# A graph network on one core: six ticks of the background stream move from the first phase to the last

## The chip, the core and the metric

The kernel runs on one core of a Trainium2 chip. The metric is the device time of one execution in microseconds (us), from three executions; the median counts. Lower is better.

## The reference, cut to what matters

```python
h = relu(layernorm(x));  x = x + L0(h, edges)    # 4 graph layers: mean over the edges, two 128x128 products, ELU
h = relu(layernorm(x));  x = x + L1(h, edges)    # 3 GCN steps of 32 features, self loops, sigmoid
h = relu(layernorm(x));  x = x + L2(h, edges)    # edge MLP of 256 features, mean over the edges, node MLP
h = relu(layernorm(x));  x = x + L3(h, edges)    # 10 hops: h = 0.9 * norm * sum(norm * h[src]) + 0.1 * h0
```

There are 50,000 nodes of 128 float32 features and 12,500 edges, sorted by destination. At most one node in four has an incoming edge. For every other node the sums over edges are zero, so that its row goes through the four modules with no neighbour at all.

## The kernel before

**Two kinds of work.** The edges are padded to 12,800 slots in 25 chunks of 512 (four tiles of 128). The graph work goes over these chunks: a node with incoming edges is treated at the last slot of its run of edges. Beside it runs the *stream*: it treats rows as if they had no edges, 512 rows a job. Its first 25 jobs (`SOURCES`) are *source jobs*: they gather the source node of each slot, and store the state of that node after every layer (the taps w0 to w10) into the second half of the tables from which the graph work gathers. The other 98 jobs take all 50,000 nodes in order and write the output; rows of nodes with edges are overwritten at the very end by the graph's result, with 98 scatters.

**Stages and ticks.** A job passes five stages: A (norm, layers 0 and 1), B (layers 2 and 3), C (norm, GCN), D (norm, node MLP), E (norm, the 0.1 factor, output). In tick k stage S works on job k - LAG[S], with lags 0, 1, 3, 5 and 7 (L289). So 123 jobs take 130 ticks, and the four norms of a tick share one small chain (`L_ag`, `L_ve`, `L_rs`, `L_nm`). In a phase that holds source jobs of stage A the inverse root `L_rs` is one power on GpSimd (L527), otherwise a square root on ScalarE with a reciprocal on VectorE.

**Five phases.** Each phase ends with a barrier and holds its graph work and a fixed number of ticks, `TICKS = [32, 20, 15, 1, 62]`.
- `prelude` (L946): counts, then walks 98 tiles to place every slot (the *walk*: VectorE L1209 and L1217, TensorE L1104 to L1111, ScalarE L1145), with 98 gathers (L1057) and 98 scatters (L1066) on GpSimd; then a serial piece, then 25 averaging matrices and comparisons on VectorE (the *means*, L1306 and L1316).
- `layer_passes` (L1415): one pass that normalises 25 chunks (gathers `gx`, ring `sxn` of SN tiles, freed by the transposes `t0`), and four layers of 25 chunks. A layer after the first gathers taps w1, w2 or w3.
- `gcn_passes` and `edge_pass`: these read taps w4 to w7.
- `hop_passes` (L2223): ten passes of 25 chunks. A chunk is four gathers on GpSimd (L2270, ring of six buffers), four transposes on TensorE (`tv`), a scan on VectorE (`run`, L2318), four transposes back (`tx`), four mixes on VectorE (`row`, L2331) and a store by SyncE. The first gather of a pass waits for all stores of the pass before. The closing scatters (L2280) wait for the stream's last store (L492). The stream does nothing on GpSimd here. The hops read taps w8, w9 and w10.

**The order.** `Graph.order` (L217) is a planner that runs before the kernel is built. Each step has an engine, a cost, the steps that it waits for and a due time; whenever a planned engine is free, of the steps that are ready it takes the one with the earliest due time. The result is a fixed list for every engine, and each engine runs its list in order, with a semaphore wait where a step needs another engine. In the first phase, tile t of the walk is due at 45 + 4.13 t and the means from 470 to 600. The stream's due times are spread evenly over the phase's planned length (L805):

```python
return (k - ticks.start) * total / max(1, len(ticks)) + stage + lead
```

with total 600 and lead -20 in the first phase, 1410 and 6 in the hops. The stage adds 0 to 6.

**What the change touches.** `Stream.__init__` (L315) makes semaphores and tiles for the taps, only where stage A has source jobs. `tap_free` (L351) makes a copy to a tap's tile wait for the stores of earlier ticks. `stream_sync` (L482) issues the tap stores, `stream_scalar` (L608) the copies `A_k1` to `E_k9`. Whether a stage works on a source job in a tick, and so has taps or the output steps `E_o` and `E_store`, is decided tick by tick in `stream_graph` (L371).

## Time and profile before

| | us |
|---|---|
| median of three executions | 4052.75 |
| lowest, highest | 4045.76, 4053.01 |
| the profiled execution | 4053.3 |
| span in its trace, first to last instruction | 4051.5 |

| engine | busy us | share of the span |
|---|---|---|
| TensorE, matmuls | 3145.7 | 78% |
| VectorE | 2938.6 | 73% |
| ScalarE | 2540.5 | 63% |
| GpSimd | 2507.0 | 62% |

Busy time leaves out waits, and also the time in which an engine's sequencer issues an instruction. In a group of instructions, the number behind "x" is the count; behind the first bar stand the busy time in us and the mean duration of one in ns; behind the second bar stands the time that the engine was idle just before them, split by what ended it. PE is TensorE, DVE VectorE, ACT ScalarE, POOL GpSimd.

### The profile page before, as it was taken

Reading aid. Unit: us, or ns where it says so; the run is one execution under the profiler, and the core shown is the slowest. Engines: PE = TensorE matmul, PEld = TensorE weight load, DVE = VectorE, ACT = ScalarE, POOL = GpSimd, SP = SyncE. Lnnn points to the kernel's source line nnn. Section 1 sums busy time; section 2 is a strip of 40 time slices with the busy share of each in tenths; the row PEclk is TensorE's granted clock in tenths of the full one; section 3 lists DMA queues with packets and bytes.
Section 4 is the critical chain, followed back from the end, with each engine's and each line's share of the span. In section 5 each row is a group of like instructions: output and inputs, shape, how many; then the busy total and the mean of one; then the engine's idle time right before and its main releaser. Section 6 shows DMA issues by size and latency. Waiting matters only on the chain. (4 is left out here: it accounts for less than half of the span.)

```text
span 4051.5 us, 53955 instructions
## 1 busy us (share of the span) xinstructions
PE 3145.7 (78%) x14556; PEld 1876.2 (46%) x14556; DVE 2938.6 (73%) x9351; ACT 2540.5 (63%) x5183; POOL 2507.0 (62%) x2398
## 2 busy tenths in 40 slices
PE   4788887668999987788749997777878787878730
PEld 1455554334555564455524443454444454455420
DVE  6777777966776776787764445888888888888850
ACT  1577776698777755677724444577767766667510
POOL 2687652287676685677633313676676667667676
PEclk9899998889999997899879998899999989988865
DMA  2233344334454452223413332333343333334321
GB/s 79 68 112 106 107 121 169 116 102 147 149 160 141 145 178 78 56 60 105 143 61 108 110 97 80 111 115 118 110 125 109 111 117 113 107 112 125 96 78 41
DMA packets 277343, 444.18 MB, mean 110 GB/s; under 512 B 68133, under 2 KB 105175, under 8 KB 276786
## 3 DMA queue, kind: packets, MB, share of 16 engines
q1 hardware_dynamic: 204850, 321.10, 23.4%
q0 software_dynamic: 72192, 119.64, 11.7%
q8 instruction: 119, 1.95, 0.2%
q14 instruction: 182, 1.49, 0.1%
HBM read 222.39 MB, written 219.37 MB: 109 GB/s over the span
## 5 line engine op out<-in xcount | busy, mean ns | idle before, releaser
L2270 POOL DMA_INDIRECT hop_V<-hop_table,g_row x980 | 996.7, 1017 | 435.1 <-issue 291.2
L1509 POOL DMA_INDIRECT layer_V<-table,g_row x294 | 299.0, 1017 | 138.6 <-issue 84.3
L1805 POOL DMA_INDIRECT gcn_V<-table,g_row x294 | 302.9, 1030 | 119.3 <-issue 97.4
L2318 DVE TENSOR_TENSOR_SCAN hop_agg<-g_follows,hop_agg,hop_ps 128x512 f32<-128x512 uint8 x250 | 317.9, 1272 | 46.7 <-PE hop_ps L2293 46.6
L2331 DVE SCALAR_TENSOR_TENSOR hop_rows<-hop_ps,g_mix,YT 128x128 f32<-128x128 f32 x1000 | 278.5, 343 | 80.4 <-PE hop_ps L2293 79.8
L643 ACT ACTIVATE all_A_xn<-all_A_x,all_L_nm,all_L_rs 128x128 f32<-128x128 f32 x492 | 202.0, 482 | 143.4 <-DVE all_L_nm L734 143.4
L2293 PE MATMUL hop_ps<-w_ident,hop_V 128*128 128x128 f32 x1000 | 173.6, 304 | 131.7 <-DMA hop_V<-hop_table,g_row 130.9
L2293 PE MATMUL hop_ps<-w_ident,hop_agg 128*128 128x128 f32 x1000 | 179.2, 310 | 67.5 <-DVE hop_agg L2318 67.1
L643 ACT ACTIVATE all_D_xn<-all_C_out,all_L_nm,all_L_rs 128x128 f32<-128x128 f32 x492 | 201.3, 482 | 23.4 <-DVE all_L_nm L734 23.4
L2293 PEld LDWEIGHTS hop_ps<-w_ident,hop_V 128*128 128x128 f32 x1000 | 126.7, 154 | 188.7 <-DMA hop_V<-hop_table,g_row 172.3
L643 ACT ACTIVATE all_E_o<-all_D_out,all_L_nm,all_L_rs 128x128 f32<-128x128 f32 x492 | 201.8, 487 | 6.1 <-DVE all_L_nm L734 6.1
L643 ACT ACTIVATE all_C_xn<-all_B_out,all_L_nm,all_L_rs 128x128 f32<-128x128 f32 x492 | 201.7, 487 | 0.0
L527 POOL TENSOR_TENSOR all_L_rs<-all_L_ve,w_power 128x16 f32<-128x16 f32 x32 | 95.0, 2968 | 153.4 <-DVE all_L_ve L724 146.0
L2293 PEld LDWEIGHTS hop_ps<-w_ident,hop_agg 128*128 128x128 f32 x1000 | 132.2, 159 | 123.7 <-DVE hop_agg L2318 107.0
L2068 POOL DMA_INDIRECT edge_V<-table,g_row x98 | 99.9, 1020 | 113.1 <-POOLq L51 53.3
L519 POOL DMA_INDIRECT all_A_x<-in_x,sort_src_c x100 | 105.9, 1059 | 101.1 <-DVE all_B_out L764 57.1
L864 POOL TENSOR_TENSOR edge_rs<-edge_ve,w_power 128x4 f32<-128x4 f32 x25 | 25.9, 1034 | 218.3 <-DVE edge_ve L851 218.2
L616 ACT ACTIVATE all_B_ex<-hop_all_psB,w_b_rel 128x512 f32<-128x512 f32 x112 | 76.7, 685 | 131.2 <-PE hop_all_psB L551 130.6
L749 DVE TENSOR_SCALAR all_A_m<-all_A_ex 128x512 f32<-128x512 f32 x246 | 107.8, 438 | 44.1 <-ACT all_A_ex L616 42.5
L1496 POOL DMA_INDIRECT layer_sx<-in_x,g_dst x98 | 103.2, 1053 | 58.2 <-issue 57.9
L697 DVE BATCH_NORM_STATS2 all_L_st<-all_A_x 128x6 f32<-128x128 f32 x492 | 106.1, 278 | 45.1 <-DMA all_A_x<-in_x,sort_src_c 32.4
L551 PE MATMUL hop_all_psD<-all_D_h,w_wn 128*128 128x512 f32 x240 | 132.4, 635 | 5.6 <-ACT all_D_n L616 2.7
(550 smaller groups left out, 9668.9 us busy)
## 6 DMA issues: line engine op xcount, KB each, us to landing
hop_table<-hop_rows SPq DMA_DIRECT2D x225, 256.0 KB
layer_mean<-mean SPq DMA_DIRECT2D x100, 256.0 KB, 3.0
all_A_x<-in_x SPq DMA_DIRECT2D x98, 256.0 KB, 2.9
out<-all_E_o SPq DMA_DIRECT2D x98, 256.0 KB
table<-pre_all_tap SPq DMA_DIRECT2D x75, 256.0 KB
table<-layer_em SPq DMA_DIRECT2D x75, 256.0 KB, 2.4
hop_V<-hop_table,g_row POOLq DMA_INDIRECT x980
hop_table<-pre_all_tap SPq DMA_DIRECT2D x50, 256.0 KB
```

Of the source, the lines that this page charges most:

```text
L519: pool.indirect_dma_start(s.b["A_x"][k % AX][:, t * D:(t + 1) * D], None, s.a["x"], bass.IndirectOffsetOnAxis(index[:, n:n + 1], 0), bound ...
L551: ins = pe.matmul(s.ps[what[0]][:, 0:n], l, r, start=j == 0, stop=j == len(lhsT) - 1)
L643: ins = act.activation(to[:, e], x[k % len(x)][:, e], ACT.Relu, bias=b[stage + "_nm"][:, t:t + 1], scale=b[stage + "_rs"][:, t:t + 1])
L697: ins = dve.bn_stats(st[:, t, :], x[k % len(x)][:, t * D:(t + 1) * D])
L749: simple(f"{stage}_m{l}", lambda j: dve.tensor_scalar(m[:], ex[:], 1.0, -1.0, ALU.min, ALU.add), (f"{stage}_e{l}", 0))
L1496: pool.indirect_dma_start(sx[c % SX][:, t * D:(t + 1) * D], None, a["x"], bass.IndirectOffsetOnAxis(g["dst"][:, k:k + 1], 0), bounds_check ...
L1509: pool.indirect_dma_start(V[q % LV][:, t * D:(t + 1) * D], None, T[l], bass.IndirectOffsetOnAxis(index[:, k:k + 1], 0), bounds_check=slots ...
L1805: pool.indirect_dma_start(V[q % GV][:, t * HG:(t + 1) * HG], None, T[4 + p], bass.IndirectOffsetOnAxis(g["row"][:, k:k + 1], 0), bounds_ch ...
L2270: pool.indirect_dma_start(V[q % HV][:, t * D:(t + 1) * D], None, table(p), bass.IndirectOffsetOnAxis(g["row"][:, k:k + 1], 0), bounds_chec ...
L2293: ins = pe.transpose(bank(q)[:, e], src[:, e], w["ident"][:])
L2318: steps.mark("run", dve.tensor_tensor_scan(agg[q % HA][:], follows[:, span_of(q % NCH)], bank(q)[:], before, ALU.mult, ALU.add))
L2331: ins = dve.scalar_tensor_tensor(out=rows[q % HR][:, e], in0=bank(q)[:, e], scalar=g["mix"][:, k:k + 1], in1=YT[:, span_of(c, t, D)], op0= ...
```

## The change

The first phase gets 26 ticks for 32, the hops 68 for 62; the layers, the GCN and the edge pass keep 20, 15 and 1. After 26 ticks stages A and B have done their 25 source jobs. C, D and E have 2, 4 and 6 left, which come with their taps w4 to w9 in the first ticks of the layers. So semaphores and tiles for taps are now made in any phase that has such jobs, waits on them are counted by the ticks of the phase, and the ring `sxn` in the layers shrinks from 4 tiles to 3. The planned lengths stay.

```diff
@@ -325,12 +325,12 @@
         self.g_in = [ctx.sem(f"{name}_all_g_in{k}") for k in range(AX)] if self.with_sources else None
         self.stored = ctx.sem(f"{name}_all_stored")
         self.parted = ctx.sem(f"{name}_all_parted")
-        self.tap_stored, self.tap = {}, {}
+        self.tap_ticks = {t: [k for k in ticks if 0 <= k - LAG[st] < SOURCES] for t, st in TAPS.items()}
+        self.tap_stored = {t: ctx.sem(f"{name}_all_{t}_stored") for t, ks in self.tap_ticks.items() if ks}
+        self.tap = {k: ctx.enter_context(nc.sbuf_tensor(f"{name}_all_tap{k}", [P, n], F32))
+                    for k, n in ((1, CH), (2, CH), (3, CH), (4, P), (5, P), (6, P), (9, CH)) if self.tap_ticks[f"w{k}"]}
         if self.with_sources:
             self.ps["T"] = ctx.enter_context(nc.psum_tensor(f"{name}_all_psT", [P, CH], F32))
-            self.tap_stored = {t: ctx.sem(f"{name}_all_{t}_stored") for t in TAPS}
-            for k, n in ((1, CH), (2, CH), (3, CH), (4, P), (5, P), (6, P), (9, CH)):
-                self.tap[k] = ctx.enter_context(nc.sbuf_tensor(f"{name}_all_tap{k}", [P, n], F32))
 
     def active(self, k):
         return [s for s in STREAM_STAGES if LAG[s] <= k < self.jobs + LAG[s]]
@@ -350,15 +350,15 @@
 
     def tap_free(self, eng, tap, k):
 
-        j = k - LAG[TAPS[tap]]
-        if self.with_sources and 0 < j <= SOURCES:
-            eng.wait_ge(self.tap_stored[tap], (32 if tap == "w9" else 16) * j)
+        n = sum(j < k for j in self.tap_ticks[tap])
+        if n and k - LAG[TAPS[tap]] <= SOURCES:
+            eng.wait_ge(self.tap_stored[tap], (32 if tap == "w9" else 16) * n)
 
     def finish(self, sp):
         if self.stores():
             sp.wait_ge(self.stored, 16 * self.stores())
         for tap, sem in self.tap_stored.items():
-            sp.wait_ge(sem, (32 if tap == "w9" else 16) * SOURCES)
+            sp.wait_ge(sem, (32 if tap == "w9" else 16) * len(self.tap_ticks[tap]))
 
     def wait(self, eng, what, k):
         self.steps.wait(eng, what, k)
@@ -498,13 +498,11 @@
                 sp.dma_start(chunk_rows(s.taps[t], k - LAG[stage]), src).then_inc(s.tap_stored[f"w{n}"], 16)
         return keep
 
-    taps = {}
-    if s.tap:
-        taps = {"A_w0": tap("A", 0, "A_xn", b["A_xn"][:]), "A_w1": tap("A", 1, "A_k1", s.tap[1][:]),
-                "A_w2": tap("A", 2, "A_k2", s.tap[2][:]), "B_w3": tap("B", 3, "B_k3", s.tap[3][:]),
-                "C_w4": tap("C", 4, "C_k4", s.tap[4][:]), "C_w5": tap("C", 5, "C_k5", s.tap[5][:]),
-                "C_w6": tap("C", 6, "C_k6", s.tap[6][:]), "D_w7": tap("D", 7, "D_xn", b["D_xn"][:]),
-                "E_w8": tap("E", 8, "E_xn", b["E_o"][:]), "E_w9": tap("E", 9, "E_k9", s.tap[9][:])}
+    taps = {"A_w0": tap("A", 0, "A_xn", b["A_xn"][:]), "D_w7": tap("D", 7, "D_xn", b["D_xn"][:]),
+            "E_w8": tap("E", 8, "E_xn", b["E_o"][:])}
+    for n, tile in s.tap.items():
+        stage = TAPS[f"w{n}"]
+        taps[f"{stage}_w{n}"] = tap(stage, n, f"{stage}_k{n}", tile[:])
     return {"A_load": load_a, "E_store": store, **taps}
 
 
@@ -657,13 +655,15 @@
     normalise("E", b["D_out"], None, "w8")
     narrow = s.ps["C"][:, P:2 * P]
     sigmoid = {"bias": w["half"][:], "scale": 0.5}
-    if s.tap:
+    if s.with_sources:
         tap("A", 1, "A_p1", s.ps["T"][:])
         tap("A", 2, "A_p2", s.ps["T"][:])
         tap("B", 3, "B_p3", s.ps["T"][:])
+    if 4 in s.tap:
         tap("C", 4, "C_g1", narrow)
         tap("C", 5, "C_g2", narrow, **sigmoid)
         tap("C", 6, "C_p6", narrow, **sigmoid)
+    if 9 in s.tap:
         tap("E", 9, "E_xn", b["E_o"][:], scale=ALPHA)
     step("A_h", b["A_h"][:], ACT.Relu, ("A_t", 0), ("A_l1", 1), ("A_p1", 1))
     for st, l in (("A", 0), ("A", 1), ("B", 2), ("B", 3)):
@@ -1407,7 +1407,7 @@
     return g
 
 
-SX, SN = 6, 4
+SX, SN = 6, 3
 LV, LM, LA, LE, LX, LR = 6, 4, 4, 4, SX, 4
 STREAM_LEAD = 6.0
 
@@ -2365,7 +2365,7 @@
         shared = {"YT": YT, "mean": mean, "inv_flat": inv_flat}
         tiles_ = stream_tiles(sb)
         begin = [sum(TICKS[:k]) for k in range(6)]
-        assert begin[5] == SOURCES + -(-N // CH) + STREAM_LAG and begin[1] >= SOURCES + STREAM_LAG
+        assert begin[5] == SOURCES + -(-N // CH) + STREAM_LAG and begin[1] >= SOURCES + LAG["B"] and begin[2] >= SOURCES + STREAM_LAG
 
         def stream_of(k):
             return lambda nc, ctx, name: Stream(nc, ctx, name, tiles_, w, a, taps, range(begin[k], begin[k + 1]))
@@ -2379,7 +2379,7 @@
         hop_passes(nc, a, w, g, shared, stream_of(4), H, xd, LENGTHS[4])
 
 
-TICKS = [32, 20, 15, 1, 62]
+TICKS = [26, 20, 15, 1, 68]
 LENGTHS = [600.0, [160.0, 140.0, 150.0, 150.0, 170.0], [140.0, 140.0, 170.0], 430.0, 140.0]
 
 
```

## Rows read from the trace of the kernel before

**Rows 1.** The page, part 4: chain of waits by line, shares of span.
```profile
POOL hop_V L2270 18%; POOL out L2280 2%; PE hop_all_psD L551 2%; PE hop_ps L2293 2%; DMA hop_V<-hop_table,g_row 1%; PE hop_all_psB L551 1%; DVE hop_rows L2331 1%; PE hop_all_psA L551 1%; DVE hop_agg L2318 0%; DMA hop_table<-hop_rows 0%; PE 
```

**Rows 2.** Busy us (count): PE, PEld, DVE, ACT, POOL; PEclk, DMA share, GB/s.
```profile
130.00:635.00 505.00, 440.27 (x2160) 263.59 (x2159) 375.66 (x1378) 387.52 (x868) 351.32 (x299) 0.97 0.35 106
672.80:786.00 113.20, 82.25 (x362) 45.02 (x362) 110.19 (x366) 75.55 (x165) 14.87 (x5) 0.92 0.34 120
786.00:1545.00 759.00, 644.90 (x3156) 405.14 (x3156) 538.23 (x1941) 564.36 (x1124) 551.78 (x538) 0.94 0.47 145
2486.10:3913.80 1427.70, 1114.37 (x5472) 693.11 (x5470) 1213.22 (x3452) 945.78 (x1870) 996.73 (x980) 0.89 0.37 113
3913.80:4051.50 137.70, 1.12 (x4) 0.72 (x4) 3.41 (x13) 0.00 (x0) 96.41 (x98) 0.50 0.11 38
```

**Rows 3.** Groups of POOL, 2500 to 3850 us; then the gather overall.
```profile
L2270 POOL DMA_INDIRECT hop_V<-hop_table,g_row x927 | 942.5, 1017 | 409.0 <-issue 275.4 <-DMA hop_table<-hop_rows 129.4 <-PE hop_ps L2293 4.3
...
L2270 POOL DMA_INDIRECT hop_V<-hop_table,g_row x980: 991/997/2922, 2486.1 to 3906.7; - x196
```

**Rows 4.** Timeline of the end: start us, us, engine and line.
```profile
3910.31 0.67 DVE L779 SCALAR_TENSOR_TENSOR all_E_o<-all_E_o,all_D_out 128x512 f32<-128x512 f32 x1
...
3913.81 1.01 POOL L2280 DMA_INDIRECT out<-YT,g_last  x1 [6.11 <-DMA out<-all_E_o]
```

**Rows 5.** Groups of the walk, 130 to 635 us; then ticks in 41:130.
```profile
L1066 POOL DMA_INDIRECT pairs<-sort_pair,sort_to x96 | 99.0, 1031 | 42.8 <-issue 26.1 <-DVE sort_to L1224 16.1 <-ACT all_E_o L643 0.6
L519 POOL DMA_INDIRECT all_A_x<-in_x,sort_src_c x82 | 86.6, 1056 | 53.7 <-DVE all_B_out L764 26.3 <-issue 26.2 <-ACT all_C_xn L643 0.6
L1104 PE MATMUL sort_ps<-YT,sort_lo_t 128*128 128x391 f32 x192 | 83.9, 520 | 5.0 <-DVE sort_base L1217 3.3 <-issue 1.5
L527 POOL TENSOR_TENSOR all_L_rs<-all_L_ve,w_power 128x16 f32<-128x16 f32 x23 | 67.8, 2947 | 28.6 <-DVE all_L_ve L724 21.2 <-ACT all_E_o L643 7.0
...
L1111 PE MATMUL sort_ps_c<-sort_hot_hi,sort_hot_lo 128*128 128x391 bf16 x97 | 33.1, 341 | 0.0
...
L734 DVE SCALAR_TENSOR_TENSOR all_L_nm<-all_L_sum,all_L_rs x3: 155/166/173, 60.9 to 108.3; 128x16 f32<-128x16 f32 x3
```

**Rows 6.** Hops, 2500 to 3850 us: busy times, groups, ticks (one L734 each).
```profile
2500.00:3850.00 1350.00, 1069.72 (x5320) 666.80 (x5320) 1147.33 (x3243) 924.69 (x1826) 941.28 (x927) 0.91 0.36 113
...
L2318 DVE TENSOR_TENSOR_SCAN hop_agg<-g_follows,hop_agg,hop_ps 128x512 f32<-128x512 uint8 x236 | 300.1, 1272 | 44.6 <-PE hop_ps L2293 44.5
L2331 DVE SCALAR_TENSOR_TENSOR hop_rows<-hop_ps,g_mix,YT 128x128 f32<-128x128 f32 x940 | 261.6, 342 | 72.0 <-PE hop_ps L2293 71.3
L2293 PE MATMUL hop_ps<-w_ident,hop_agg 128*128 128x128 f32 x944 | 165.2, 304 | 49.7 <-DVE hop_agg L2318 49.2
L2293 PE MATMUL hop_ps<-w_ident,hop_V 128*128 128x128 f32 x944 | 160.8, 300 | 124.4 <-DMA hop_V<-hop_table,g_row 123.7
...
L734 DVE SCALAR_TENSOR_TENSOR all_L_nm<-all_L_sum,all_L_rs x57: 149/167/217, 2514.1 to 3831.9; 128x16 f32<-128x16 f32 x57
```

**Rows 7.** Layers: busy times, a ScalarE group; then first-phase copies (600:800).
```profile
786.00:900.00 114.00, 75.69 (x292) 41.61 (x292) 71.16 (x334) 95.98 (x207) 91.50 (x88) 0.81 0.34 108
...
L874 ACT ACTIVATE layer_sxn<-layer_sx,layer_s_nm,layer_s_rs 128x128 f32<-128x128 f32 x100 | 41.1, 483 | 9.9 <-DVE layer_s_nm L855 9.8
...
L624 ACT ACTIVATE pre_all_tap<-all_E_o 128x512 f32<-128x512 f32 x8 | 5.1, 634 | 0.0
...
L624 ACT ACTIVATE pre_all_tap<-pre_all_psC,w_half 128x128 f32<-128x128 f32 x8 | 2.9, 367 | 1.7 <-PE pre_all_psC L588 1.7
```

**Rows 8.** Two hop passes, columns as in rows 2.
```profile
2629.70:2769.60 139.90, 110.77 (x569) 67.90 (x569) 123.49 (x347) 100.46 (x199) 99.41 (x99) 0.95 0.37 116
2911.30:3058.10 146.80, 116.39 (x592) 72.64 (x590) 127.92 (x367) 103.73 (x204) 98.78 (x98) 0.93 0.37 114
```

**Rows 9.** Timeline of one gather under a clip of VectorE.
```profile
2703.78 0.40 DVE L749 TENSOR_SCALAR all_A_m<-all_A_ex 128x512 f32<-128x512 f32 x1
...
2703.81 1.24 POOL L2270 DMA_INDIRECT hop_V<-hop_table,g_row  x1 [0.30 <-issue]
```

## The prediction

> **What bounds the kernel.** The profile page comes first. Its chain of waits gives 18% of the span to one GpSimd line, the gather of the hops [rows 1]; the rest is spread thinly, so one list for the whole span doesn't do. I read busy times by stretch next [rows 2]: the walk of the sort (130 to 635 us), the means after it (672.8 to 786), the layers (to 1545), the hops (2486 to 3914) and the last scatters. The stages between layers and hops are untouched.
>
> In the hops VectorE is busiest, 1213 of 1428 us, and GpSimd shows 997. Yet GpSimd sets the pace: inside 1350 us its 927 gathers take 942.5, the fixed 0.3 us after each ("issue") takes 275.4, the store that ends each pass takes 129.4 in 9 waits, and the wait for a free buffer 4.3 [rows 3]. That sums to 1351.6 and leaves nothing. A pass of 98 gathers is 98 x 1.31 = 129 us plus a boundary of 14.4, some 143. VectorE and TensorE follow with slack: the ring of six buffers almost never made a gather wait. At the end hops and stream tie: the last stream store's input is made at 3910.3 and the 98 scatters start at 3913.8 on that store [rows 4].
>
> In the walk no engine is alone the bound: TensorE is busy 440 of 505 us (87%), and GpSimd, once its gaps are counted, 90% (below). In the means VectorE is busy 110.2 of 113.2 [rows 2].
>
> **The change, part by part.** A stream tick is one step of all five stages. Six leave the first phase, where nearly every engine is filled, and six come to the hops, where only GpSimd is and a hop tick gives GpSimd nothing to do.
>
> First phase, walk. The planner gives tick k the due time k x 600/32 - 20 before and k x 600/26 - 20 after, and the sort's last tile 450 in both. So by the last tile 25.1 ticks were due and 20.4 will be: 4.7 fewer. The trace agrees with the rule: 3 ticks ahead of 130 us plus 23 in the walk [rows 5] had passed by 635. Price of a tick: TensorE's 440.3 less the sort's own matmuls (83.9, and two groups of about 33) is 291, over 23 ticks 12.6 us; at the 87% that TensorE holds, 14.5 us. 4.1 of the ticks leave the walk (59 us); 0.6 was due ahead of tile 0 and is worth perhaps 6, at a hop tick's VectorE time. Sum 65. Bounds: from below 35, if GpSimd is the limit (a rival); from above 4.7 x 505/23 = 103, as if the tiles cost nothing. I take 65, as TensorE's is the share nearest to full.
>
> First phase, means. When they begin, 5.5 ticks were left and (26 - 21.5) = 4.5 will be. VectorE is full there, so the missing tick is worth its VectorE time, 10.3 us by the hops' rows [rows 6]: 10. The serial steps between walk and means keep their length. Together -75.
>
> Layers. They still run 20 ticks, but the first six carry the last source jobs of stages three to five: six E_k9 copies of 0.634 us, and in two ticks three narrow copies of at most 0.367 (these copies are shown from the first phase), so 3.8 + 2.2 = 6.0 us of ScalarE [rows 7]. ScalarE is 84% busy in the first 114 us: 6.0/0.84 = 7, of which I take 6. TensorE gets in two ticks six small instructions each, at 0.3 us like a transpose [rows 6] 4 us, beside that; VectorE loses six E_o of 0.67 [rows 4]. SP issues 28 tap stores (w4 to w6 twice, w7 four times, w8 six, w9 and w10 twelve) less 6 output stores; behind one stands the next load or store, which is wanted only chunks later. The copies wait for the tap stores of the tick before, issued some 38 us earlier (759/20); if one were late, the rest of ScalarE's queue would stand behind it. The bounds are 0 and 15. The thinner ring of normalised tiles (4 to 3) costs nothing: the waits of that write are for VectorE's shift alone, 9.8 us, with none for the transposes that free the tile [rows 7]. If that cover went, part of the 1.2 us of four transposes would show in 25 chunks, which the bound of 15 takes in.
>
> Hops. 68 ticks for 62, 0.6 more a pass. A tick costs VectorE (1147.3 - 300.1 - 261.6)/57 = 10.3 us and TensorE (1069.7 - 165.2 - 160.8)/57 = 13.0 [rows 6]. So VectorE goes from 121.3 to 127.5 of 143 us (89%), TensorE from 111.4 to 119.2 (83%). Two passes of before show such a load: one with VectorE busy 123.5 of 139.9 us (88%) was the shortest, one with 127.9 was 146.8 long [rows 8]. The price inside a pass is nothing while the ring holds. What is exposed is the boundary, where the last chunk waits its turn behind stream steps on TensorE and VectorE before GpSimd may begin the next pass. Between those two passes 4.4 us of VectorE went with 6.9 us of length, but there a longer pass also takes in more stream, so this is the upper end (6.2 x 6.9/4.4 = 9.7 a pass) and nothing the lower. I stay near the lower, by the buffers that are never waited for: 1.5 us a boundary, a tenth of the 14.4, 13 in all, and 3 for the end, where the scatters wait for the last tick.
>
> One interference speaks against the move. A gather begun under VectorE's clip of 0.40 us took 1.24 us where the median is 0.997 [rows 9, 3]. On average a gather takes 1.017, so 980 gathers lose 20 us in 62 ticks, 0.3 a tick: six ticks cost 2 us. The Trainium skill (SBUF — State Buffer, "Who interferes with whom") says that VectorE in a two-port mode and GpSimd shut each other out for a whole instruction; by that rule each of the four clips a tick could cost its full length, 6 x 4 x 0.40 = 10 us. The mean of the trace says that most fall beside the critical part, so the 2 stands. Hops: +18, bounds 0 and 100.
>
> Sum: -75 + 6 + 18 = -51. The profiled execution took 4053.3 us (span 4051.5), half a microsecond above the median of 4052.75. 4053.3 - 51 = 4002.
>
> **Rivals.** (a) GpSimd binds the walk. It has 196 sort transfers at 1.03 + 0.3 and a tick's four fetches (1.056 + 0.3) and power (2.95), 8.4 us: 261 + 23 x 8.4 = 454 of 505 us. Taking 4.1 ticks leaves 419; if the 51 us of waits stay, the walk loses 35. For it: those waits are on TensorE and VectorE results and may be the shape of the order. Against: some of them are for what fewer ticks make earlier. Time: 4053 - 35 - 6 - 10 + 24 = 4026 (24 is layers and hops as above).
>
> (b) The due times don't bite: the planner fills free slots, so 26 ticks run as early as before, the walk keeps its 505 us and only ticks behind it vanish, 5.5 x 10 = 55. Time: 4053 - 55 + 24 = 4022. Against: 26 ticks at 635 us is what the due times ask for.
>
> (c) VectorE becomes the bound of the hops. Then a tick costs 10.3 us at full use and 12.1 at the present 85%: 62 to 73 us for six, 4053 - 75 + 6 + 67 = 4051, no change. Against is the buffer wait of 4.3 us and the shortest pass at 88%. The Trainium skill (Perfetto Trace Analysis, "Identifying the Most-Contended Engine") names the engine with the highest occupancy as the one to work on, which is VectorE here. This hangs on GpSimd's 0.3 us gaps, which don't count as busy and which rows 3 show to be 275 us.
>
> (d) Slower: TensorE's queue can't go above its present 78% in the hops, because each step waits in order for a step of another engine. Then six ticks cost 6 x 13.0/0.78 = 100 us, the gathers begin to wait for buffers, and the time is 4053 - 75 + 6 + 100 = 4084. It decides from 6.9 us a pass on. Against: TensorE held 87% in the walk with the same stream.
>
> (e) Hops and boundaries hide everything, and the walk's tick is worth 20 us, near the upper bound of 22: 4053 - (82 + 6 + 10) + 6 + 4 = 3965.
>
> **Numbers.** Forecast 0.57 (its own range 3980 to 4022), (a) 0.13, (b) 0.05, (c) 0.11, (d) 0.07, (e) 0.07. A measurement of this kernel tells about 0.2%, 8 us, from no change. Faster by more (under 4044.6): forecast, (a), (b), (e) and a little of (c), 0.83. Within: 0.08. Slower: (d) and the rest of (c), 0.09. The range leaves out (d), the top of (c) and the bottom of (e): 3966 to 4050.
>
> **What would show it.** Right: the first layer gather begins near 713 us (788 before); the walk's last tile ends near 570 with about 21 ticks passed; layers last 765 us for 759; in the hops the gathers' wait for buffers stays under 20 us, the mean boundary goes from 14.4 to about 16, VectorE is at 88 to 90%, and the scatters still start within some 6 us of the last gather. Wrong: gathers that wait for TensorE in the hops (c, d), a walk ending past 590 (a, b), or scatters that start long after the last gather because the stream comes last.

## The result, and the profile after

The changed kernel takes 4028.80 us (median of five runs, 4020.26 to 4035.49), the kernel before 4052.75 us in its five (4045.76 to 4053.02): ratio 0.995, 95% interval 0.9936 to 0.9963. That is 24 us faster, where 51 were forecast. The sign held and the size did not; 4028.8 lies above the forecast's own range, which ended at 4022. The profiled execution of after is the fastest of its five (4020.26 us), so the ledger below sums to 33 us; the other nine are the distance from that execution to the median.

The ledger, in the two profiled executions, is cut at the first gather of each phase; the walk goes from the first to the last L1217, the means from the first L1306:

| stretch | before, us | after, us | difference | forecast |
|---|---|---|---|---|
| to the first walk tile | 127.3 | 119.6 | -7.7 | in the walk's 65 |
| walk of 98 tiles | 507.8 | 436.1 | -71.7 | -65 |
| serial piece | 37.7 | 33.9 | -3.8 | 0 |
| means | 115.5 | 104.2 | -11.3 | -10 |
| layers | 779.7 | 785.3 | +5.6 | +6 |
| GCN and edge stages | 918.2 | 916.7 | -1.5 | 0 |
| hops, first to last gather | 1421.6 | 1474.2 | +52.6 | +15 |
| last gather to first scatter | 6.1 | 10.8 | +4.7 | +3 |

One pair of executions leaves each line uncertain by some us: with their instructions and order unchanged, the layers took 782.6 to 790.4 us in the runs below with the new `TICKS`, for 776.2 to 779.7 in those with the old. So their +5.6 is nearer +9.

Busy times by stretch, as in [rows 2]: walk, means, layers, hops, scatters.

```profile
119.60:555.70 436.10, 382.63 (x1846) 225.92 (x1844) 345.55 (x1275) 323.15 (x720) 332.22 (x289) 0.97 0.35 102
589.60:693.80 104.20, 71.51 (x320) 41.36 (x320) 96.26 (x326) 64.51 (x142) 19.32 (x12) 0.86 0.43 153
693.80:1479.10 785.30, 663.24 (x3221) 419.96 (x3220) 539.55 (x1966) 574.84 (x1152) 556.20 (x540) 0.93 0.47 147
2395.80:3870.00 1474.20, 1171.51 (x5823) 722.90 (x5822) 1269.91 (x3655) 1039.51 (x2058) 994.52 (x980) 0.92 0.35 112
3880.90:4018.40 137.50, 0.00 (x0) 0.00 (x0) 0.00 (x0) 0.00 (x0) 96.29 (x98) 0.50 0.11 38
```

The walk in the kernel before:

```profile
127.30:635.10 507.80, 442.39 (x2169) 264.94 (x2169) 378.46 (x1389) 388.51 (x869) 354.12 (x299) 0.97 0.35 106
```

TensorE's share of the walk is 87.7%, for 87.1% before (442.4 of 507.8). GpSimd is busy 332.2 us there, and 289 gaps of 0.3 us come on top: 419 of 436 us, 96%. In the kernel before this was 354.1 + 90 = 444 of 508, 87%. So its own time fell by 25 us and its idle time by 47, from 64 to 17 us. The page's chain of waits by engine, and by line against [rows 1]:

```profile
POOL 9%; issue 3%; PE 1%; DMA 0%; DVE 0%; ACT 0%; DVEq 0%; POOLq 0%; ACTq 0%
POOL hop_V L2270 6%; POOL out L2280 2%; PE hop_all_psD L549 0%; PE hop_ps L2293 0%; DMA hop_V<-hop_table,g_row 0%; DVE hop_rows L2331 0%; DMA hop_table<-hop_rows 0%; PE hop_all_psB L549 0%; PE hop_all_psA L549 0%; ACT all_C_xn L641 0%; ACT 
```

The gather's share fell from 18 to 6% of the span, but that says little: followed back from the end, the chain reaches to 2485 us in the kernel before and breaks off at 3429 us here. Over what it covers, the gather has 47% before (736 of 1566 us) and 44% now (260 of 590). The POOL group of the hops in a window as long as that of [rows 3], 2410 to 3760 us:

```profile
L2270 POOL DMA_INDIRECT hop_V<-hop_table,g_row x888 | 898.8, 1012 | 451.9 <-issue 266.0 <-DMA hop_table<-hop_rows 184.1 <-PE hop_ps L2293 1.8
```

In 1350 us there are 888 gathers for 927. Their mean is no longer, the wait for a buffer is 1.8 us, so the ring of six held. What grew is the wait that ends on the store of a pass, 129.4 to 184.1. The gaps inside passes sum to 295.5 us before and 295.6 after; the nine boundaries went from 14.4 to 20.5 us on average, 9 x 6.1 = 55 us. All of the hops' growth lies there.

The timeline of the longest boundary (23.37 us), rows of three engines (start us, us, engine and line; chunks of a pass are numbered 0 to 24):

```profile
3562.92 0.99 POOL L2270 DMA_INDIRECT hop_V<-hop_table,g_row  x1 [0.30 <-issue]
...
3566.99 1.06 PE L2293 MATMUL hop_ps<-w_ident,hop_V 128*128 128x128 f32 x4
...
3573.25 1.27 DVE L2318 TENSOR_TENSOR_SCAN hop_agg<-g_follows,hop_agg,hop_ps 128x512 f32<-128x512 uint8 x1
...
3574.44 0.40 DVE L749 TENSOR_SCALAR all_B_m<-all_B_ex 128x512 f32<-128x512 f32 x1
...
3574.75 0.42 DVE L749 TENSOR_SCALAR all_A_m<-all_A_ex 128x512 f32<-128x512 f32 x1
3575.09 0.75 DVE L752 SCALAR_TENSOR_TENSOR all_B_h<-hop_all_psB,w_b_rel,all_B_m 128x512 f32<-128x512 f32 x1
3575.75 0.74 DVE L752 SCALAR_TENSOR_TENSOR all_A_h<-hop_all_psA,w_b_rel,all_A_m 128x512 f32<-128x512 f32 x1
...
3576.41 1.12 DVE L2331 SCALAR_TENSOR_TENSOR hop_rows<-hop_ps,g_mix,YT 128x128 f32<-128x128 f32 x4
...
3577.44 0.86 DVE L697 BATCH_NORM_STATS2 all_L_st<-all_D_out 128x6 f32<-128x128 f32 x4
...
3578.22 0.68 DVE L779 SCALAR_TENSOR_TENSOR all_E_o<-all_E_o,all_D_out 128x512 f32<-128x512 f32 x1
...
3580.80 1.27 DVE L2318 TENSOR_TENSOR_SCAN hop_agg<-g_follows,hop_agg,hop_ps 128x512 f32<-128x512 uint8 x1
...
3583.34 1.12 DVE L2331 SCALAR_TENSOR_TENSOR hop_rows<-hop_ps,g_mix,YT 128x128 f32<-128x128 f32 x4 [1.27 <-PE hop_ps L2293]
...
3587.28 0.99 POOL L2270 DMA_INDIRECT hop_V<-hop_table,g_row  x1 [23.37 <-DMA hop_table<-hop_rows]
```

The transposes of chunk 24 are done at 3568.0. Its scan runs at 3580.8. The scan of chunk 23 at 3573.25 is followed by 6.3 us of VectorE work in an order written before the run: 1.1 us are the rows of chunk 23, the rest is the stream's clips, ELU sums, statistics and output sum. Then come the last rows at 3583.3 and the store. Averaged over the nine boundaries, the wait from those transposes to the scan went from 2.8 to 7.1 us, and the stream's VectorE work between the last gather and the last rows from 4.3 to 8.4. That is late chunk work, behind stream steps that stand ahead of it.

At the end, against [rows 4]:

```profile
3877.35 0.68 DVE L779 SCALAR_TENSOR_TENSOR all_E_o<-all_E_o,all_D_out 128x512 f32<-128x512 f32 x1
...
3880.87 1.01 POOL L2280 DMA_INDIRECT out<-YT,g_last  x1 [10.85 <-DMA out<-all_E_o]
```

The walk's GpSimd groups, against [rows 5]:

```profile
L1066 POOL DMA_INDIRECT pairs<-sort_pair,sort_to x96 | 97.1, 1011 | 40.3 <-issue 24.8 <-DVE sort_to L1224 14.3 <-DVE all_B_out L764 0.9
L517 POOL DMA_INDIRECT all_A_x<-in_x,sort_src_c x76 | 79.3, 1044 | 29.7 <-issue 22.4 <-DVE all_B_out L764 6.7 <-ACT all_C_xn L641 0.6
L525 POOL TENSOR_TENSOR all_L_rs<-all_L_ve,w_power 128x16 f32<-128x16 f32 x19 | 56.1, 2953 | 4.2 <-DVE all_L_ve L724 3.9
```

GpSimd's idle time ahead of the stream's fetches, issue gaps included, fell from 53.7 to 29.7 us and ahead of the powers from 28.6 to 4.2. The ticks in the walk (with three ahead of 120 us, the last of which is the first here):

```profile
L734 DVE SCALAR_TENSOR_TENSOR all_L_nm<-all_L_sum,all_L_rs x20: 166/176/220, 119.5 to 554.7; 128x16 f32<-128x16 f32 x20
```

The layers' copies, 690 to 1000 us, against [rows 7]:

```profile
L622 ACT ACTIVATE layer_all_tap<-all_E_o 128x512 f32<-128x512 f32 x6 | 3.8, 626 | 0.0
L622 ACT ACTIVATE layer_all_tap<-layer_all_psC,w_half 128x128 f32<-128x128 f32 x4 | 1.4, 362 | 0.4 <-PE layer_all_psC L586 0.4
```

They took 3.8 and 1.9 us (with two more of 0.27).

### The profile page after: what moved, and what is told of

Same layout as the page of the kernel before. It is cut to its first block and busy times, and to the rows that moved or that the text cites. A ratio compares the mean times of both kernels' runs of the same rounds, so it can differ in the third digit from the quotient of the medians.

```text
span 4018.4 us, 53995 instructions
## 1 busy us (share of the span) xinstructions
PE 3134.9 (78%) x14556; PEld 1865.7 (46%) x14556; DVE 2937.9 (73%) x9357; ACT 2555.2 (64%) x5201; POOL 2483.4 (62%) x2392
## 5 line engine op out<-in xcount | busy, mean ns | idle before, releaser
L2270 POOL DMA_INDIRECT hop_V<-hop_table,g_row x980 | 994.5, 1015 | 489.9 <-issue 293.8
L641 ACT ACTIVATE all_A_xn<-all_A_x,all_L_nm,all_L_rs 128x128 f32<-128x128 f32 x492 | 202.0, 483 | 135.2 <-DVE all_L_nm L734 133.9
L641 ACT ACTIVATE all_D_xn<-all_C_out,all_L_nm,all_L_rs 128x128 f32<-128x128 f32 x492 | 201.4, 483 | 18.0 <-DVE all_L_nm L734 17.8
L641 ACT ACTIVATE all_E_o<-all_D_out,all_L_nm,all_L_rs 128x128 f32<-128x128 f32 x492 | 201.7, 487 | 11.4 <-DVE all_L_nm L734 11.4
L641 ACT ACTIVATE all_C_xn<-all_B_out,all_L_nm,all_L_rs 128x128 f32<-128x128 f32 x492 | 201.7, 486 | 0.0
L749 DVE TENSOR_SCALAR all_A_m<-all_A_ex 128x512 f32<-128x512 f32 x246 | 107.4, 437 | 64.8 <-ACT all_A_ex L614 62.7
L549 PE MATMUL hop_all_psD<-all_D_h,w_wn 128*128 128x512 f32 x264 | 143.1, 624 | 9.4 <-ACT all_D_h L614 5.3
L614 ACT ACTIVATE all_B_ex<-hop_all_psB,w_b_rel 128x512 f32<-128x512 f32 x124 | 84.8, 684 | 96.4 <-PE hop_all_psB L549 95.8
L525 POOL TENSOR_TENSOR all_L_rs<-all_L_ve,w_power 128x16 f32<-128x16 f32 x26 | 76.9, 2958 | 104.5 <-DVE all_L_ve L724 104.2
L549 PE MATMUL hop_all_psA<-all_A_h,w_root 128*128 128x512 f32 x244 | 138.9, 653 | 1.9 <-DVE all_A_h L752 1.5
L749 DVE TENSOR_SCALAR all_B_m<-all_B_ex 128x512 f32<-128x512 f32 x246 | 109.3, 444 | 38.4 <-ACT all_B_ex L614 37.6
```

Of the source, the lines that this page charges most:

```text
L549: ins = pe.matmul(s.ps[what[0]][:, 0:n], l, r, start=j == 0, stop=j == len(lhsT) - 1)
L614: s.steps.mark(what, act.activation(to, s.ps[what[0]][:, 0:n], func, **kw))
L641: ins = act.activation(to[:, e], x[k % len(x)][:, e], ACT.Relu, bias=b[stage + "_nm"][:, t:t + 1], scale=b[stage + "_rs"][:, t:t + 1])
L749: simple(f"{stage}_m{l}", lambda j: dve.tensor_scalar(m[:], ex[:], 1.0, -1.0, ALU.min, ALU.add), (f"{stage}_e{l}", 0))
L2270: pool.indirect_dma_start(V[q % HV][:, t * D:(t + 1) * D], None, table(p), bass.IndirectOffsetOnAxis(g["row"][:, k:k + 1], 0), bounds_chec ...
```

## The experiments

Lengths of stretches and boundaries are from the profiled execution of each run, and ratios are to the kernel before; a time from a single execution is said to be so. A boundary is GpSimd's mean idle time between two passes of the hops. Where work is shortened, the rest of each tile keeps old values, so these kernels don't compute the result.

**Parts of the change.** `code_only` is the kernel before with the whole diff but the ticks (so a ring of three normalised tiles).

> The changed kernel's code with the ticks of before (32, 20, 15, 1, 62), so that what is left of the change is the ring of 3 for 4 normalised tiles in the layers. Theory: the ring costs nothing, time 4045 to 4053 and the layers at 779.7 us to within 3. Rival: the ring is part of the 5.7 us that the layers gained, then they take 783 and more.

4048.2 us, ratio 0.9994 (0.9983 to 1.0005); layers 777.7 for 779.7. As expected, the bookkeeping and the thinner ring cost nothing.

The next three leave three ticks in the first phase, or put the six into the layers, or into the GCN stage, in this order:

```diff
-TICKS = [26, 20, 15, 1, 68]
+TICKS = [29, 20, 15, 1, 65]
+TICKS = [26, 26, 15, 1, 62]
+TICKS = [26, 20, 21, 1, 62]
```

> The changed kernel with half of the move: 29 ticks in the first phase, 65 in the hops. First phase: half of the 94 us, so the first layer gather near 741 us. Hops: if the boundary grows with load alone, it is midway, 17.5 us, and the time is the mean of the two kernels, 4041. If it comes from the order (planned VectorE costs fill the planned length of the hops only near 68 ticks, and only late stream steps are put ahead), the boundary stays at 14.5 to 16 and the time is 4015 to 4030.

> The changed kernel with the six ticks given to the layers (26 ticks there) and 62 in the hops as before. This isolates the first phase: its end should again be near 694 us, and the boundaries of the hops again near 14.4 us with 1422 us from the first to the last gather. The layers then show what six ticks cost where TensorE and ScalarE are filled: at 14 to 16 us a tick 85 to 95 us, time 4045 to 4055. If a tick in the layers costs under 9 us, the time is under 4020 and the hops were the dearer place.

> The changed kernel with the six ticks given to the GCN phase (21 ticks there), 62 in the hops. The layers took 53 us for six ticks beyond their taps' 5.7 and the hops 57. The GCN phase has VectorE and TensorE at 78% and 72% and its own pass boundaries: if a tick costs VectorE's time plus nothing, as in the hops, it takes 504 + 55 to 65 us and the time is near 4015; if the phase has slack, 504 + 30.

With 65 ticks: 4038.2 us (0.9982, 0.9973 to 0.9992), boundary 16.8 us, hops 1441.0, walk 478.8. The walk gives back 29 us for the first three ticks and 43 for the next, the hops charge 19 and 33. Boundary and time are nearer to what the expectation gave to load (17.5 us, 4041) than to order (14.5 to 16, up to 4030). Six ticks in the layers cost 53 us (838.5 for 785.3), where 85 to 95 were expected, and leave hops of 1414.3: 4010.0 us (0.9902, 0.9881 to 0.9923). In the GCN stage they cost 76 (579.9 for 504), more than the 65 expected at most: 4039.9 in a single execution. The hops' price of 57 is therefore no bargain, and 4010 was to be had by the same move.

**Priority for the chunks that end a pass.** One edit, in both kernels; it makes steps of TensorE, VectorE and the store due earlier:

```diff
+        if c >= NCH - 3 and p < HOPS - 1:
+            due -= 40.0
```

> The changed kernel with one edit in the hops' planner input: in the first nine passes the TensorE and VectorE steps and the store of the last three chunks are due 40 us earlier, so that no stream step that is late by its due time is put ahead of them. Nothing is computed less. Theory (order): the 55 us that the hops gained lie in nine boundaries (mean 20.5 us for 14.4), because stream steps were put ahead of the last chunks' steps in the fixed order (8.4 us of VectorE and 12.2 us of TensorE between the last gather and the last row, for 4.3 and 6.3). Then the boundary falls to 12 or 13 us, the hops by 65 to 75 us, the scatters still start within 15 us of the last gather, and the time is near 3960. Rival (load): the engines are simply fuller, and what is pushed back must be paid elsewhere: gathers then wait for buffers inside the passes, or the scatters start 40 us and more after the last gather, and the time stays within 15 us of 4029.

> The kernel before with the same edit in the hops (last three chunks of nine passes due 40 us earlier). Theory (order): the boundary falls from 14.4 to 12 or 13 us, as in the changed kernel, 9 x 2 = 15 to 20 us in all, time near 4035; the difference between the changed kernel and the one before with this edit in both is then the move without its boundary cost, some 85 us. Rival (load): the boundary of before has no stream in front that matters, so nothing changes, 4050.

Changed kernel: 4011.7 us (0.9911, 0.9891 to 0.993), boundary 20.5 to 17.5, but 24.9 us instead of 10.8 before the scatters. Kernel before: 4043.3 (0.9993, 0.9981 to 1.0005), boundary 12.2, and 17.9 before the scatters for 6.1. In the changed kernel neither expectation held: the boundary did not reach 12 or 13 us, and the time did not stay within 15 us of 4029. The order can shorten a boundary; what is pushed back comes out in part at the end.

**Which engine's load?** First VectorE's clips and ELU sums on 128 of 512 columns (L749, L752); then TensorE's stream products on half their columns (L549), from the third tick of a phase on; then one in four of ScalarE's normalising passes (L641), from tick 12 on; then all three. The fixed order stays.

```diff
-dve.tensor_scalar(m[:], ex[:], 1.0, -1.0, ALU.min, ALU.add)
+dve.tensor_scalar(m[:, 0:P], ex[:, 0:P], 1.0, -1.0, ALU.min, ALU.add)
+m = n if k < s.ticks.start + 2 else n // 2
-pe.matmul(s.ps[what[0]][:, 0:n], l, r, ...)
+pe.matmul(s.ps[what[0]][:, 0:m], l, r[:, 0:m], ...)
-for t in range(TPC):
+for t in range(TPC if k < 12 else 1):
```

> The changed kernel with the same order and counts, but the stream's eight ELU instructions of a tick (four clips, four combinations on VectorE) work on 128 of their 512 columns in every phase; the rest of those columns keeps stale values. VectorE loses some 2.7 us a tick, TensorE nothing. If VectorE sets the length of a hop pass (pass = its busy time + 20.7 us, as in both kernels), the boundary of 20.5 us falls by 9 and more, to the floor of 11 or 12, and the hops by 80 us. If TensorE's queue does, VectorE's saving leaves the boundary at 18 to 20. In the walk, where TensorE is 87.5% busy in both kernels, the length should hardly move (under 15 us of 436) if TensorE sets it.

> The changed kernel with the same order and counts, but the stream's nine wide products of a tick work on 256 of their 512 columns from the third tick of each phase on; the other half keeps stale values. TensorE loses some 2.8 us a tick, VectorE nothing. If VectorE sets the hop pass, the boundary stays at 18 to 20.5 us. If TensorE does, it falls to 11 to 14 us and the hops by 60 to 80 us. In the walk the theory that TensorE sets the price of a tick expects 19 x 2.8/0.877 = 55 to 60 us less than 436; if GpSimd or ScalarE sets it, under 20.

> The changed kernel with the same order and counts, but from tick 12 on ScalarE normalises one of the four tiles in each of the stages A, C, D and E; the other tiles keep stale values. ScalarE loses some 4.6 us a tick, the other engines nothing. The halves of VectorE and TensorE left the boundary at 20.2 and 19.6 us, so neither alone sets it. If ScalarE does, the boundary falls to 11 to 15 us and the walk shrinks by 40 us and more; if no engine alone does (order, or several at once), the boundary stays at 18 to 20 and the walk at 430 or so.

> The three shortenings together: ELU instructions of VectorE on 128 of 512 columns, products of TensorE on 256 of 512 from the third tick of each phase, normalisation by ScalarE on one tile of four from tick 12; the rest keeps stale values. The order stays. Theory (several engines are full at once in the boundary): with all three freed it falls to 11 to 13 us, the hops by 65 to 85 us, and the walk by 60 us and more. Rival (the fixed order holds it by waits on latency, whatever the load): it stays above 16.

Busy times of 2410 to 3760 us, first in the changed kernel, then with VectorE's work shortened:

```profile
2410.00:3760.00 1350.00, 1088.27 (x5455) 670.81 (x5453) 1159.97 (x3304) 984.85 (x1953) 898.18 (x888) 0.93 0.34 111
2410.00:3760.00 1350.00, 1089.76 (x5510) 676.56 (x5510) 1033.65 (x3336) 988.53 (x1959) 897.97 (x896) 0.93 0.36 112
```

The same stretch with TensorE's:

```profile
2410.00:3760.00 1350.00, 935.50 (x5417) 706.90 (x5417) 1160.54 (x3332) 970.22 (x1940) 901.64 (x888) 0.88 0.36 112
```

With ScalarE's:

```profile
2410.00:3760.00 1350.00, 1091.47 (x5473) 681.29 (x5473) 1160.84 (x3314) 730.71 (x1225) 904.11 (x890) 0.92 0.36 111
```

With all three:

```profile
2410.00:3760.00 1350.00, 942.59 (x5549) 751.19 (x5547) 1052.61 (x3418) 715.35 (x1225) 918.61 (x912) 0.84 0.37 113
```

In single executions these took 4003.5, 4036.2, 4020.2 and 3963.1 us; boundaries 20.2, 19.6, 19.8 and 17.4. Taking 126 us from VectorE, 153 from TensorE or 254 from ScalarE leaves the boundary where it was: no engine's load alone bounds it. The three together gain only 3 of the 6 us. With the products halved TensorE's mean granted clock in this window was lower, 0.88, and 0.84 with all three, for 0.93, so part of what the narrower products save may be lost there. Of the hops' 11 us under VectorE's shortening 9 are shorter gathers (mean 1006 ns for 1015), not boundaries. The walk stayed at 437, 445, 435 and 434.

**The order.** That leaves the order, which the planner writes from assumed durations. Its steps of the hops sum to 1332 us of VectorE with 62 ticks and 1404 with 68, where it has 1410 for the stream. On the chip, in the timeline above, each VectorE instruction begins some 0.09 us before the shown end of the one ahead (3573.25 + 1.27 = 3574.52, and the next starts at 3574.44). `true_costs` lowers the assumed durations of VectorE and ScalarE by that, so VectorE's plan falls to 1260; `fuller_plan_before` raises VectorE's in the kernel before by 0.05, to 1407 us. No instruction that the kernel issues differs, only the order (in the trace 204 table loads of ScalarE for 206, and 192 for 194). The edit stands in `hop_graph`; the other has `== "dve"` and `+ 0.05`.

```diff
+    for s, (engine, takes, *rest) in g.steps.items():
+        if engine in ("dve", "act") and 0.4 < takes < 2.0:
+            g.steps[s] = (engine, takes - 0.09, *rest)
```

> The changed kernel with only the planner's costs changed in the hops: each VectorE and ScalarE step between 0.4 and 2 us is planned 0.09 us shorter, since on the chip the next instruction begins about that long before the end of the one before. Planned VectorE work then no longer fills the planned hops (some 1250 of 1410 us for 1405). Theory (order: stream steps are put ahead of the last chunks because in the plan they are late): the boundary falls to 15 to 17 us and the time to 3985 to 4000. Rival (load): 20 us and 4020 to 4030 as in the changed kernel.

> The kernel before (62 ticks in the hops, no other edit) with only the planner's VectorE costs in the hops raised by 0.05 us a step between 0.4 and 2 us, so that planned VectorE work is some 1410 of 1410 us, as full as the changed kernel's plan. The work on the chip is that of before. Theory (a full plan, not the load of the chip, makes the boundary): it goes from 14.4 to 18 us and more and the time from 4050 to 4085 or more. Rival (the shorter costs helped for another reason, or 68 ticks are needed for the long boundary): it stays under 16 and the time within 10 us of 4050.

The POOL group of `true_costs`, 2420 to 3770 us:

```profile
L2273 POOL DMA_INDIRECT hop_V<-hop_table,g_row x916 | 935.6, 1021 | 415.5 <-issue 304.7 <-DMA hop_table<-hop_rows 108.1 <-PE hop_ps L2296 2.7
```

And of `fuller_plan_before`, 2500 to 3850 us, beside [rows 3]:

```profile
L2273 POOL DMA_INDIRECT hop_V<-hop_table,g_row x908 | 918.0, 1011 | 432.3 <-issue 290.7 <-DMA hop_table<-hop_rows 140.9 <-PE hop_ps L2296 0.6
```

The profile puts two of the nine boundaries of `true_costs`, and one of `fuller_plan_before`, down to "issue", so 108.1 and 140.9 us are the sums of seven and eight. `true_costs`: boundary 15.5 us, 1.8 before the scatters, 3982.3 us (0.9842, 0.9825 to 0.9859). In the changed kernel the order alone is worth 47 us. The other way the kernel before, with 62 ticks, gets boundaries of 17.6 (18 and more were expected), 14.0 before the scatters and 4087.3 us (1.0093, 1.0076 to 1.011). So the assumed durations lengthen the boundary, with and without the six ticks; that this is because the plan is full is the reading that fits, and not the whole of it, as 1407 us of plan give 17.6 us and 1404 with six more ticks 20.5.

The planner's own times, which `Graph.order` works out and keeps, show more. Run on these kernels without the chip, it gives for the hops (first to last gather):

| | planned VectorE, us | boundary, planned | measured | hops, planned | measured |
|---|---|---|---|---|---|
| before | 1332 | 15.0 | 14.4 | 1409 | 1421.6 |
| `ticks_29_65` | 1368 | 18.5 | 16.8 | 1441 | 1441.0 |
| changed kernel | 1404 | 21.7 | 20.5 | 1469 | 1474.2 |
| `fuller_plan_before` | 1407 | 19.7 | 17.6 | 1451 | 1446.6 |
| `true_costs` | 1260 | 15.2 | 15.5 | 1411 | 1436.1 |

So the longer boundary stood in the plan, and the chip carried it out. The name `true_costs` says too much: with its durations the plan is 25 us shorter than the chip's hops, with the old ones of the changed kernel 5. What is shown is that they give the better order.

The same edit on `layers_26`; in every stage of the changed kernel; and there with `TICKS = [26, 16, 15, 1, 72]`:

> The kernel with 26, 26, 15, 1 and 62 ticks and the planner's shorter costs in the hops. With 62 ticks the plan of the hops was not full (some 1330 of 1410 us), so by the order theory little changes: boundary 12 to 13.5 us for 13.4, time 4000 to 4010. If the shorter costs help by a better interleave in general, the boundary falls under 12 and the time under 3998.

> The changed kernel with the shorter planned costs (0.09 us less for VectorE and ScalarE steps between 0.4 and 2 us) in all five phases, not in the hops alone. In the hops as there: boundary 15.5, time 46 us under the changed kernel. If the walk and the layers too are ordered for a plan that is fuller than the chip, they lose another 10 to 40 us (3945 to 3972); if they are bound by an engine's time, nothing (3975 to 3990).

> The changed kernel with the VectorE and ScalarE costs of the planner 0.09 us lower in every stage, and TICKS [26, 16, 15, 1, 72]: four more ticks leave the layers' phase for the hops. The layers' phase gets 4 x 8.9 = 36 us shorter (from the 53 us that six ticks cost there). If a tick in the hops costs 5 us once the plan has room (29 us for six, my theory), the hops get 20 us longer and the time is 3960 to 3975 us. If the hops are by now full, so that a tick costs 10 us or more (the rival: at 71 ticks the kernel before lost more than at 62), it is 3985 us or more.

`layers_26_true_costs` takes 4000.8 us (0.9892, 0.9875 to 0.9908). Its first to last gather is 1408.8 for 1436.1, plus 0.3 for 1.8 before the scatters: with the shorter durations on both sides, six ticks cost the hops 29 us instead of 57. In every stage the edit gives 3980.7 (0.9834, 0.9818 to 0.9851), which can't be told from the edit in the hops alone. But the first layer gather comes at 709.7 us there, for 693.8 to 701.2 in the six runs with the first phase of the changed kernel, and the layers are 7 to 15 us shorter, so the edit does not help everywhere. These two are the fastest kernels measured that do the whole work. Four ticks more from layers to hops give 3992.5 (0.9865, 0.9848 to 0.9881), and the expected saving in the layers did not come. The layers of `true_costs_everywhere`:

```profile
709.70:1485.10 775.40, 664.64 (x3221) 417.02 (x3220) 546.25 (x1967) 572.92 (x1152) 552.35 (x541) 0.94 0.48 149
```

And of `ticks72`:

```profile
706.60:1478.70 772.10, 623.90 (x2981) 388.46 (x2980) 506.40 (x1822) 512.22 (x1024) 551.94 (x540) 0.93 0.48 146
```

TensorE, VectorE and ScalarE lose 41, 40 and 61 us of work and GpSimd nothing, and the phase shortens by 3.3 us for 36 expected. By its sum GpSimd paces it, which no run tests: 552 busy, 540 gaps of 0.3 (162) and the waits for the stores that end a layer (about 50). Between 16 and 20 ticks are nearly free in the layers; the six above 20 cost 53 (with the old durations there). The hops charged 25 us for the four (9.7 to the last gather, 15.4 before the scatters), so 72 is too many; its profiled execution was the slowest of its four, 11 us above the median, so that the 25 may be some us too high.

**What sets the walk?** `root_on_scalar` moves the inverse root from GpSimd to ScalarE and VectorE, as in the hops (first diff, in the planner's graph; the steps follow it); `power_short` takes the same power on 4 of 16 columns, the order unchanged (second diff); `all_short_before` is the kernel before with the three shortenings.

```diff
-        if s.with_sources:
+        if False:
```

```diff
+        n = 4 * TPC if k < 2 else TPC
-pool.tensor_tensor(s.b["L_rs"][:], s.b["L_ve"][:], s.w["power"][:, 0:4 * TPC], ALU.pow)
+pool.tensor_tensor(s.b["L_rs"][:, 0:n], s.b["L_ve"][:, 0:n], s.w["power"][:, 0:n], ALU.pow)
```

> The changed kernel, but in the first phase too the inverse root of a tick is ScalarE's square root with a reciprocal on VectorE, in place of GpSimd's power of 2.95 us. The walk of 436 us held its length when VectorE, TensorE and ScalarE were shortened alone and all together (437, 445, 435, 434), while GpSimd is busy 418 us of it with its 0.3 us gaps. Theory (GpSimd sets the walk after the change): 19 powers less are 57 us; the walk falls by 40 to 55 us, the time to 3975 to 3990. Rival (the fixed order sets it): it stays within 15 us of 436. If ScalarE's 19 x 2.9 us more make it the bound, it falls by 15 to 30.

> The changed kernel with GpSimd's power taken on 4 of its 16 columns from the second tick on (the rest of the weights is left stale); order and every other instruction stay. The power took 2.95 us for 128x16 each of 19 times in the walk; a 128x4 power takes about 1.03 us. If GpSimd's own work sets the walk of 436 us, the walk falls by 19 x 1.9 = 36 us, to 400 to 410 us; if the fixed order or another engine sets it, it stays above 425 us. Hops unchanged (boundary 19 to 21 us) or a little lower, as GpSimd's wait there is for others. Time 3975 to 3990 us under the first, 4010 to 4020 us under the second.

> The kernel before with the same three shortenings as all_short (narrower work of VectorE, ScalarE and TensorE in the stream's steps, the rest of each tile left stale; the order of the steps is that of before). Asked of the walk of 507.8 us. If GpSimd's instructions and the order set the walk (my theory), it stays at 500 to 510 us, as the walk of the changed kernel stayed at 434 to 445 us under every shortening. If the load of the other engines set it (the rival, which is how the prediction priced a tick at 14.5 us), it falls below 480 us. Hops: boundaries of 14.4 us fall to 11 to 13 us; time 3985 to 4010 us.

The power in the walk of `power_short`, beside the L525 row above:

```profile
L526 POOL TENSOR_TENSOR all_L_rs<-all_L_ve,w_power 128x4 f32<-128x4 f32 x19 | 20.4, 1071 | 5.5 <-DVE all_L_ve L725 5.3
```

The 19 powers took 20.4 us for 56.1, and the walk 411.0 for 436.1: 25 of the 36 us came out, a little less than the 26 to 36 expected if GpSimd sets the walk (a single execution, 3998.9 us; TensorE's granted clock was 1.00 in this walk for 0.97). `all_short_before` has 53 us less VectorE work, 56 less TensorE and 63 less ScalarE in its walk, which shortens by 16 (491.5, at a clock of 0.92 for 0.97; a single execution, 3990.9 us). So after the change the power chiefly sets the length, while less work of the other engines left it at 434 to 445. Whether it does so by its time on GpSimd or by its place in the chain of each tick, where VectorE waits for its result, these runs don't separate. Of the walk before neither expectation held: it moved, by less than the load theory asked. Its boundaries fell to 12.4 us, as expected. `root_on_scalar` took work from GpSimd and made the walk longer, which neither expectation allowed (453.6, 4046.5 us, 0.9996, 0.9986 to 1.0006): it also lengthens the chain of each tick on the other engines, and GpSimd then waits 103 us ahead of the fetches for `all_B_out`. The planner gives 16 us more for it as well (460 for 444). It tells nothing of GpSimd alone.

## Why the prediction was half right

**Where it was right.** The due times bite: 22 ticks had passed when the walk ended, 26 before, which excludes rival (b). Means and end came within 2 us of their terms, the layers within 3 (taking +9), and the ring SN = 3 was free, as `code_only` shows. The ring of six never made gathers wait, so the hops lost nothing inside a pass and rivals (c) and (d) fell: VectorE stands at 86% of the hops, TensorE at 79%, and lightening either leaves the boundary at 20 us. Rival (e) had the walk's tick nearest, 20 us, but the hops hid nothing. Rival (a)'s 4026 is the time nearest to 4028.8 by luck: it gave the walk 35 us, which gave 72.

**Where it was wrong: the boundary term.** The step "1.5 us a boundary, a tenth of the 14.4, 13 in all" was 6.1 us a boundary, 55 in all. The place was named, the size was not worked out: the prediction had the upper end of 9.7 a pass from [rows 8] and went near the lower because the gathers wait for no buffer. That wait says that chunks keep pace inside a pass. It says nothing of how late the last chunk is, since six buffers absorb it there and nothing does at a pass's end. The cause also lay outside every row read, but in the source: with 68 ticks the planner's own times had boundaries of 21.7 us for 15.0. In them the whole change is -87 us in the first phase, +5 in the layers and +66 from the first hop gather to the first scatter, measured -94.5, +5.6 and +57. The size could have been had beforehand. Of the hops' +57 some 28 are order (57 less the 29 that remain when both tick counts have the shorter durations). Set against all four runs with 62 ticks and the old durations, boundaries of 13.4 to 14.4, the six ticks cost 63 and the order's part is 34. The rest is the load of six ticks, which no experiment divides further.

**The walk's tick** was priced at 14.5 us and measured 71.7/4 = 17.9. No engine's own time prices it: GpSimd with its gaps was as full as TensorE before, 87% each, and is 96% full after, but a tick is only 8.4 us of GpSimd. Rival (a) named GpSimd and kept its waits, 51 us in its count and 64 in the ledger's; they fell to 17, so that its floor of 419 was almost reached. Those 47 us are the larger part of the walk's gain. Why they fell is only partly settled: `all_short_before` gives 16 us to the load of the other engines; the rest would be the order, which was not tried by itself. The planner's times have it, with a walk of 444 us for 507. Together with the serial piece (-3.8, not forecast) the first phase gave 94.5 us for 75.

So the first phase gave 20 us more than forecast and the hops took 39 more. The net for the profiled run is -33, and -24 for the medians.

**Interference.** 2 us were forecast for gathers under clips; the mean went from 1017 to 1015 ns. The Trainium skill (SBUF — State Buffer, "Who interferes with whom") would have allowed 10, by the prediction's estimate. The trace agrees that there is such a loss (last section), but it did not grow here. The rule of the most occupied engine (the Trainium skill, Perfetto Trace Analysis, "Identifying the Most-Contended Engine") pointed at VectorE; 126 us less of its work moved no boundary.

## What to carry to other kernels

- Where a fixed order is written from assumed durations, read the planner's own times, and each engine's sum in the plan, before work is moved. Here they held the growth of the boundary beforehand, and 0.09 us more or less in the assumed durations made 47 us.
- An engine that never waits for a buffer shows slack only inside a loop. At a barrier between passes the length is the latency of the last chunk, and work beside it lengthens that first.
- Price a moved step in the stage that it leaves and in each that could take it, and count the gaps between instructions when an engine is called full. An engine's share alone is not the price: a walk tick was 12.6 us of TensorE, 8.4 of GpSimd, and worth 17.9. The price can have a knee: four ticks out of 20 gave the layers 3 us, six above 20 cost 53.

## What the hardware showed

- Shown durations of neighbouring VectorE instructions overlap by 0.08 to 0.09 us (median 0.082 in the changed kernel), those of ScalarE by 0.10, so a sum of means overstates the engine's time.
- Hop gathers that overlap a clip of VectorE (L749, 0.42 us) by 50 ns or more took 1056 ns on average (210 of 980, changed kernel), the others 1004. With clips of 0.23 us it was 1018 (174) and 1003, and the mean of all fell from 1015 to 1006 ns.
- GpSimd's power follows its columns: 2.95 us for 128x16, 1.07 for 128x4. A line through the two, an estimate, gives 0.157 us a column over a base of 0.44.
